# The first projection's norm: roots behind chunks 4 and 7, half of the second scaling on ScalarE, x asked sooner, values as one fp32 array

### What is the reference?

```python
x = x + _L0_xattn_ref(_layernorm(x), ctx_4096, wq, wk, wv, wo, ln_w)
...
def _L0_xattn_ref(hidden_states, encoder_hidden_states, wq, wk, wv, wo, ln_w):
    x = _rmsnorm(hidden_states, ln_w)      # a second norm, over the layernorm
    q = x @ wq.T       # 32 heads of 32
    k = encoder_hidden_states @ wk.T       # 8 heads of 32
    v = encoder_hidden_states @ wv.T
    scores = q k / sqrt(32); attn = softmax(scores); out = attn v
    return out @ wo.T
```

### What does the change do?

The two roots move in GpSimd's queue behind the splits of chunks 4 and 7. Of the second norm's four scalings, ScalarE does tiles 0 and 1, VectorE tiles 2 and 3. The third and fourth parts of x are both asked after chunk 4's loads. The values are evacuated by VectorE alone into one fp32 array, which the attention reads directly; `vx`, its laying and the wait for it are gone, and one staging slot for later keys moves from the low values' room to an array of its own. In attention the storing of the inverse sums is asked behind the packing of the maxima, and the reciprocal moves from tile 11 to tile 15 of a group.

```diff
 SP
-                    if 2 <= c < 6 and (b == 0 or c >= 4):
+                    if b == 0 and 2 <= c < 4:
                         load_x(c - 2)
+                    if c == 4:
+                        load_x(2)
+                        load_x(3)
...
                         load_sums(g - 1)
-                        store_inverses(g - 1)
                     if g + 1 < KV0:
                         pack_max(g + 1)
                     if g > 0:
+                        store_inverses(g - 1)
                         load_inverses(g - 1)
 PE
-                        pe.wait_ge(xn_ready, b * (4 * TT) + (p * TT + t + 1))
+                        if p == 0 and t < 2:
+                            pe.wait_ge(xs_ready, 2 * b + t + 1)
+                        else:
+                            pe.wait_ge(xn_ready, b * (4 * TT) + (p * TT + t + 1))
...
-                        pe.wait_ge(vx_ready, b * KV0 + g + 1)
...
-                        mm = pe.matmul(ps[strip(j), OB0, :], vx[:, g % 2, 2 * u + i, :], e, start=first, stop=last, skip_group_check=True)
+                        mm = pe.matmul(ps[strip(j), OB0, :], v0[:, 2 * u + i, g * HD0:(g + 1) * HD0], e, start=first, stop=last, skip_group_check=True)
 ACT
                 g_split(G_Q0)
-                for k in range(8):
-                    evac(k, stage(ST_K0 + k)[0] if k < 4 else v0h[:, 2 * k - 8:2 * k - 6, :].rearrange("p a n -> p (a n)"), F_KV0, G_KV0 + 7)
+                sc.wait_ge(ln_pool, b * NLN + 2)
+                for t in range(2):
+                    sc.activation(xn[:, t, :], xn[:, t, :], ACT.Copy, scale=rstd[:, t:t + 1]).then_inc(xs_ready, 1)
+                for k in range(4):
+                    evac(k, stage(ST_K0 + k)[0], F_KV0, G_KV0 + 7)
 POOL
                     g_split(G_KV0 + c)
                     ctx_split(0, c)
-                    if c in (3, 5):
-                        inv_root((c - 3) // 2)
+                    if c == 4:
+                        inv_root(0)
+                inv_root(1)
...
-                lay_values(0)
-                lay_values(1)
...
-                    if 0 < g < KV0 - 1:
-                        lay_values(g + 1)
 DVE
                     v.wait_ge(ln_pool, b * NLN + 2)
-                    for t in range(TT):
+                    v.sem_inc(xn_ready, 2)
+                    for t in range(2, TT):
                         v.tensor_scalar(xn[:, t, :], xn[:, t, :], rstd[:, t:t + 1], None, ALU.mult).then_inc(xn_ready, 1)
...
-                        w = slice(2 * k - 8, 2 * k - 6)
-                        evac(k, k, v0l[:, w, :].rearrange("p a n -> p (a n)"), v0h[:, w, :].rearrange("p a n -> p (a n)"))
+                        wait_bank(v, b, F_KV0, k, G_KV0 + 7)
+                        v.tensor_copy(v0[:, 2 * k - 8:2 * k - 6, :].rearrange("p a n -> p (a n)"), ps[:, k, :]).then_inc(acc_evac, 1)
...
-                        if g > 0 and i == 11:
+                        if g > 0 and i == GT - 1:
                             invert0(g - 1)
```

More of the change, by code:

```diff
@@ L59 @@
 F_KV0, F_WO0, F_K1, F_BASE, F_V1, F_KV1, F_WO1, F_BW = 0, 1, 2, 3, 4, 5, 6, 10
-V_KV0, V_Q0, V_K1, V_V1, V_KV1 = 0, 8, 16, 24, 32
+V_KV0, V_Q0, V_K1, V_V1, V_KV1 = 0, 4, 12, 20, 28
 NACC = 96
@@ L66 @@
 NDONE = 7 * 11
-NEV = 40
+NEV = 36
 SLOT_S, SLOT_C, SLOT_E, SLOT_V, SLOT_A, SLOT_F, NSLOT = 0, 2, 4, 6, 8, 12, 16
@@ L162, in block_program @@
         with ExitStack() as part:
-            v0h = sb("v0h", [P, C0, KV0 * HD0], F32R, part)
-            v0l = sb("v0l", [P, C0, KV0 * HD0], F32R, part)
+            v0 = sb("v0", [P, C0, KV0 * HD0], F32, part)
             with ExitStack() as inner:
@@ L169, in block_program @@
                 stx = sb("stx", [P, 4, T], F32R, inner)
+                stv = sb("stv", [P, 4, T], F32R, inner)
             with ExitStack() as inner:
@@ L174, in block_program @@
                 ql = sb("ql", [P, KV0, T], F32R, inner)
-                vx = sb("vx", [P, 2, C0, HD0], F32, inner)
                 esum = sb("esum", [P, R0, 2 * T], F32, inner)
@@ L254, in block_program @@
         m_packed = [sem(f"m_packed{i}") for i in range(2)]
-        vx_ready = sem("vx_ready")
+        xs_ready = sem("xs_ready")
         ones0_laid = sem("ones0_laid")
@@ L409, in stage @@
                 k = 2 * (slot - SLOT_V)
-                room = v0l[:, :, :].rearrange("p (s a) n -> p s (a n)", s=4)
-                return room[:, k, :], room[:, k + 1, :]
+                return stv[:, k, :], stv[:, k + 1, :]
             if slot >= SLOT_F:
```

### Where does the old version spend its time?

One profiled execution on the slowest core, in us unless ns is written; L12 is line 12 of the kernel. 1 busy time (PEld: TensorE's weight loads), 2 busy tenths in 40 slices (PEclk: granted clock), 3 DMA queues, 4 the chain that ended last, 5 costly groups with the idle time before them and its releaser, 6 DMA issues.

```text
span 3506.5 us, 43736 instructions
## 1 busy us (share of the span) xinstructions
PE 3411.0 (97%) x17152; PEld 2652.5 (76%) x17152; DVE 1745.3 (50%) x2412; ACT 1560.0 (44%) x2455; POOL 1045.9 (30%) x527
## 2 busy tenths in 40 slices
PE   7999999999999999999989999999999999999998
PEld 6654678788888888887776547787888888888876
DVE  5765322554564454454457643225545545645544
ACT  3455322454454454454324553225544544544542
POOL 4565543112112102202444655431031121121023
PEclk9999999999999999999999999999999999999999
DMA  5221334212112112111252213342121121121012
GB/s 161 76 52 25 115 120 150 91 30 82 46 28 82 49 28 81 49 22 35 83 172 64 52 28 115 120 147 90 37 79 43 35 80 43 29 82 48 22 40 78
DMA packets 220894, 246.24 MB, mean 70 GB/s; under 512 B 46512, under 2 KB 155056, under 8 KB 220656
## 3 DMA queue, kind: packets, MB, share of 16 engines
q1 hardware_dynamic: 220688, 243.44, 23.6%
HBM read 197.64 MB, written 33.16 MB: 66 GB/s over the span
## 4 chain that ended last, share of the span: by engine, by line
PE 90%; DVE 4%; ACT 2%; DMA 1%; POOL 1%; issue 1%; SPq 0%; ACTq 0%; DVEq 0%; POOLq 0%
PE ps L723 22%; PE ps L725 22%; PE ps L724 22%; PE ps L853 9%; PE ps L863 4%; PE ps L812 4%; PE ps L882 4%; PE ps L898 1%; ACT e L1298 1%; DVE nmax L1756 1%; PE ps L787 1%; PE ps L886 1%; DVE act L1545 1%; POOL cl L1375 0%; DVE stats L1534 0%
## 5 line engine op out<-in xcount | busy, mean ns | idle before, releaser
L1138 ACT ACTIVATE ph<-ps 128x512 fp32r<-128x512 f32 x768 | 459.1, 598 | 759.4 <-PE ps L853 759.2
L1524 DVE TENSOR_TENSOR pl<-ps,ph 128x512 fp32r<-128x512 f32 x768 | 511.6, 685 | 324.5 <-ACT ph L1138 323.2
L1375 POOL TENSOR_TENSOR gl<-graw,gh 128x1024 fp32r<-128x1024 f32 (+1 forms) x204 | 420.1, 2060 | 778.9 <-ACT gh L1138 778.9
L1756 DVE TENSOR_REDUCE nmax<-ps 128x1 f32<-128x1536 f32 x256 | 449.9, 1758 | 389.0 <-PE ps L725 388.7
L1375 POOL TENSOR_TENSOR qwl<-qraw,qwh 128x1024 fp32r<-128x1024 f32 x64 | 154.4, 2413 | 1427.2 <-ACT qwh L1138 1427.2
L1138 ACT ACTIVATE gh<-graw 128x1024 fp32r<-128x1024 f32 (+1 forms) x204 | 188.4, 923 | 678.6 <-PE ps L725 649.6
L853 PE MATMUL ps<-ident,e 128*128 128x128 f32 x3072 | 457.9, 272 | 0.9 <-ACT e L1298 0.9
L853 PEld LDWEIGHTS ps<-ident,e 128*128 128x128 f32 x3072 | 380.8, 140 | 101.7 <-DVE pl L1524 1.7
L1298 ACT ACTIVATE e<-ps,nmax 128x1536 f32<-128x1536 f32 x256 | 394.2, 1540 | 114.8 <-DVE nmax L1756 114.8
L1625 DVE TENSOR_REDUCE half<-ps 128x1 f32<-128x512 f32 x512 | 323.7, 685 | 136.8 <-PE ps L812 136.8
L723 PE MATMUL ps<-ph,v1h 128*128 128x512 f32 x768 | 329.2, 429 | 6.0 <-DVE pl L1524 3.6
(11 more groups left out here) (187 smaller groups left out, 5829.4 us busy)
## 6 DMA issues: line engine op xcount, KB each, us to landing
graw<-in_wo_dram SPq DMA_DIRECT2D x80, 512.0 KB, 3.5
qraw<-in_wq_dram SPq DMA_DIRECT2D x64, 512.0 KB, 5.0
craw<-in_ctxT_dram SPq DMA_DIRECT2D x32, 512.0 KB, 3.8
rb<-inv1s SPq DMA_DIRECT2D x64, 256.0 KB, 4.3
graw<-in_w_kv_dram SPq DMA_DIRECT2D x48, 256.0 KB, 2.7
graw<-in_wq_dram SPq DMA_DIRECT2D x16, 512.0 KB, 4.6
qp<-qh SPq DMA_DIRECT2D x128, 64.0 KB, 2.0
graw<-in_wbase_dram SPq DMA_DIRECT2D x16, 512.0 KB, 3.4
```

The costliest lines, as they stand in the source:

```text
L1138: return sc.activation(o, i, ACT.Copy, scale=scale)
L1375: return po.tensor_tensor(o, i, h.bitcast(F32), ALU.subtract)
L1524: return v.tensor_tensor(o, i, h.bitcast(F32), ALU.subtract)
L1756: v.tensor_reduce(nmax[:, j % 2, t:t + 1], ps[:, s_bank(j, t):s_bank(j, t) + 3, :].rearrange("p a n -> p (a n)"), X, ALU.max, negate=True) ...
```

### How fast was the old version?

| | before |
|---|---|
| median of 3 runs | 3506.71 us (3503.5 to 3507.1) |
| profiled execution | 3508.26 us, span 3506.5 us, granted clock 0.994 |
| busy: PE | 3411.0 us (97%) |
| busy: DVE | 1745.3 us (50%) |
| busy: ACT | 1560.0 us (44%) |
| busy: POOL | 1045.9 us (30%) |
| chain that ended last | PE 90%, DVE 4%, ACT 2%, DMA 1%, POOL 1% |

### Did it help?

The edit saved 0.63% of the run time.

The changed kernel takes 3483.74 us (median of 4 runs, 3482.24 to 3487.89) against 3505.88 us for the kernel before (4 runs beside it, 3503.5 to 3507.1). The ratio is 0.9937, with a 95% interval of 0.9926 to 0.9949: faster by 22.1 us, where 3485 was forecast.

The account below looks back on a forecast made before the run. The prediction took TensorE, busy 97% of the span, to bound the kernel. From 3506.7 us it took 26.5 us of waits and clock and added 5 us for later scalings and evacuations: about 3485 us, range 3478 to 3494.

Parts of the forecast that it names:

- 20.5 us of waits: First projection of both batches: TensorE's four waits for GpSimd's low context parts, 20.5 us in all, would leave its path.
- some 6 us of TensorE's clock: First projection of both batches: of the clock loss around the waits, about 6 us was estimated to go.
- a loss of 8.7 us: Two 48 us stretches: granted clock of 0.93 and 0.89 read as losses of 3.4 and 5.3 us.
- 5 us back: End of each projection: scalings and evacuations end later after the last matmul, costing 2.5 us per batch, 5 us in all.
- The 4.5 us: After the second root: VectorE's two scalings, half of four, would take some 4.5 us before eight evacuations.
- The strongest way to a slower kernel: Attention: later reciprocal delays GpSimd's pair sums, TensorE waits 2 us in some fourteen groups, 28 us, giving 3513; slower 0.03.

### Why was the prediction right?

**The main cause.** The gain is the place of the two roots in GpSimd's in-order queue. GpSimd makes the low parts that TensorE's projection needs; with a root between two splits it stood 7 to 10 us until VectorE's statistics were done, and the splits of chunks 4 and 6 stood behind it. With only the roots moved, TensorE's waits for low context parts went from 20.5 to 1.8 us and the kernel from 3507.42 to 3495.17 us (ratio 0.9959, 0.9946 to 0.9972); with everything else of the change kept and only the roots put back, it took 3506.63 us, a ratio of 0.9998 (0.9988 to 1.0008) to the kernel before. The other parts bring the rest, some 8 to 10 of the 22 us, and only once the roots have moved.

**What was removed, and the term that was too small.** The forecast took off 20.5 us of waits and some 6 us of TensorE's clock. The waits went in full. The two projections shortened by 13.4 and 15.6 us, 29.0 us in all, so that 8.5 us came on top of the waits. The granted clock went from 0.93 to 1.00 over 7 to 55 us and from 0.89 to 1.00 over the second projection. In the old order six to ten matmuls of 512 columns behind each wait stood 0.43 us apart (behind the two waits of 3.2 us only after a few at full pace), the others 0.23 us: the lower of the two levels (1.2 and 2.4 GHz) and the upper, with a granted clock of 0.50 over 38 to 42 us. The first matmuls of chunk 4 of the second batch, before and after (start, duration; the next start tells the pace):

```profile
1786.25 0.80 PE L723 MATMUL ps<-ch,gh 128*128 128x512 f32 x1 [8.41 <-POOL cl L1375]
1786.84 0.63 PE L724 MATMUL ps<-cl,gh 128*128 128x512 f32 x1
1787.27 0.63 PE L725 MATMUL ps<-ch,gl 128*128 128x512 f32 x1
```

```profile
1766.18 0.40 PE L724 MATMUL ps<-ch,gh 128*128 128x512 f32 x1
1766.41 0.40 PE L725 MATMUL ps<-cl,gh 128*128 128x512 f32 x1
1766.65 0.39 PE L726 MATMUL ps<-ch,gl 128*128 128x512 f32 x1
```

Added up over all starts, the time beyond the full pace (an estimate, at 0.23 us for 512 columns and 0.12 us for 256) falls from 11.0 to 2.6 us, which is the 8.5 us. The forecast read a loss of 8.7 us from the granted clock of two stretches and kept part of it back for the kernel's start. The first nine matmuls do still stand 0.43 us apart, but the granted figure there is 1.00 before and after (7 to 12 us): the start was never in that loss, and the 6 us were 2.5 us short. That 8.7 comes so close to 8.5 is in part luck: the two stretches end before the projections do (0.87 over 55 to 68 and over 1803 to 1816 us), and in part of their time at the lower clock TensorE only waited.

**What was given back: the right size by the wrong engine.** The forecast gave 5 us back, as VectorE would scale two tiles in 4.5 us and then evacuate eight banks. The tail between the projection and the first query matmul did grow, by 1.65 and 2.7 us, 4.3 us together. But VectorE's two scalings took 1.42 us, and they are not on the chain of waits. What held the first evacuation was ScalarE's queue: the split of the query weights (1.06 us from 49.06, when TensorE let the room go), its two scalings (2.08 us), and only then the first bank; VectorE, done at 50.3 us, stood idle 2.37 us. In the second batch the transposes behind it also ran at the lower clock, 3.23 us on the chain for 2.20, with a granted clock of 0.78 in 1789 to 1796 us.

**The scaling's price hung on who ran beside it.** The 4.5 us were taken from the kernel before, where four scalings took 8.99 us. There GpSimd's splits ran at the same time. The first batch's scalings before and after, and an operation on 4 elements:

```profile
50.88 8.99 DVE L1558 TENSOR_SCALAR act<-act,rstd 128x1024 f32<-128x1024 f32 x4 [1.13 <-POOL rstd L1389]
```

```profile
48.92 1.42 DVE L1554 TENSOR_SCALAR act<-act,rstd 128x1024 f32<-128x1024 f32 x2 [3.46 <-POOL rstd L1395]
...
29.31 1.44 DVE L1537 TENSOR_SCALAR ve<-mv 128x4 f32<-128x4 f32 x1
```

One tile takes 0.75 us (0.747 to 0.754) when GpSimd is idle and 1.76 to 2.86 us beside its subtractions. The Trainium skill, page "SBUF — State Buffer", section "Who interferes with whom", says that VectorE and GpSimd share one pair of ports, which a VectorE instruction uses in its two-port modes or with two inputs in SBUF, and that the one that comes second is then blocked until the other's instruction ends. The trace agrees (it does not show the mode), down to the operation on 4 elements per partition (0.17 us otherwise) that took 1.44 us from 29.31 and ended with GpSimd's split at 30.7 us.

**The smaller parts.** Without ScalarE's half the kernel took 3490.95 us and with x asked as before 3489.53 us, one run each, against 3483.74 (3482.24 to 3487.89). In the stage they lose 6.0 and 6.6 us: 2.3 and 3.0 us in the tails, where all four scalings stand on VectorE or two meet GpSimd's split of the query weights, and 3.7 and 3.6 us in the projections, where TensorE waits 1.0 and 1.8 us for low context parts in the second batch. With x asked as before that is the later x. Without ScalarE's half the last x parts came later too, though nothing in that edit moves them, so that only its 2.3 us in the tails speak for ScalarE's half. These losses overlap with what the roots alone leave out (they win 15.6 us of the stage's 24.7), and are not to be added. That the values as one array matter is only argued, as no run took that part out alone: VectorE's four operations on them take 2.40 us on the chain in either form, so that what it frees is ScalarE's time for the two scalings.

**What was rightly left at nothing.** The strongest way to a slower kernel was the reciprocal of the sums moved later in attention. All between the end of one stage and the start of the next kept its time: 1681.8 us before and 1682.1 us after from the first query matmul of one batch to the first projection matmul of the other.

**The sum.** In the two profiled executions -29.0 and +4.3 make -24.7 us, against -26.5 and +5, which is -21.5. Both errors go the same way: 2.5 us more taken off and 0.7 us less given back, 3.2 us in all. The medians moved only 22.1 us, as the profiled execution of the kernel before (3508.26 us) was 2.4 us above its median. So the mechanism was right and its terms good to 3 us; that 3485 lies within 1.3 us of the measured 3483.74 is in part luck.

### What carries over to other kernels?

In an in-order queue that feeds the bottleneck, look at what each small operation waits for, not at what it costs: a root of 1 us held up the splits behind it for 7 to 10 us. Move it behind the last piece that the bottleneck needs early, and then follow the queue to its end, since the same late result now meets the hand-over to the next stage. Take a duration for a moved VectorE operation from a place where GpSimd does what it will do beside the new one.

### What did the runs show of the hardware that was not expected?

VectorE's scaling of a 128x1024 fp32 tile took 0.75 us alone and up to 2.86 us beside GpSimd's subtraction, and a start only 1.1 us later turned 1.42 us for two tiles into 3.57 us. The granted clock of a stretch read 1.00 although its first matmuls stood 0.43 us apart, so that figure alone does not show a slow start.
